# A routed 64-expert kernel: widths of the expert matmuls, skipped tiles, blank rows, loop shape, 12 weight buffers and the order of the first masks

### Which function is being tuned?

```python
# x: (64, 32, 256) f32, 2048 tokens. Layer 0: per-sample channel mixing, then a mixture of 8 low-rank maps
x = x + L0_ffn(L0_cond(x, itok_B_0_7, weights, bias), U, V, W1, b1, W2, b2)
# Layer 1: per-sample linear map, then 64 experts, top 6, each expert takes at most C rows
h = einsum('bsi,bio->bso', x, W[id]) + b[id][:, None, :]
scores = softmax(h @ gate_w.T); topk_w, topk_idx = top_k(scores, 6); topk_w /= topk_w.sum(-1) + 1e-20
C = 2 * ((2048 * 6 + 63) // 64)                      # 384; the mean load of an expert is 192 rows
buf[expert, pos] = h[token]                          # pos < C
g = einsum('ecd,efd->ecf', buf, w_gate)              # F = 176
u = einsum('ecd,efd->ecf', buf, w_up)
eo = einsum('ecf,edf->ecd', silu(g) * u, w_down)
y[token] += eo[expert, pos] * topk_w                 # scatter-add over the six choices
x = x + y + shared_swiglu(h, sh_gate, sh_up, sh_down)   # FS = 352
```

### Which lines change?

Each expert's gate and up run once, on the narrowest of 160, 224, 288 or 384 columns that holds its rows, chosen by nested conditions on the number of rows instead of on a count of thresholds. An expert with at most 128 rows skips the down matmuls of its second tile. The blank rows that fill a tile are no longer added anywhere: the indirect DMA leaves out row numbers over 2047, and the two sums have no spare rows. SyncE and GpSimd run all 64 experts in one loop of eight unrolled steps, and SyncE's look-ahead for filling blank slots is eight. Twelve weight buffers, made of tiles of the earlier stages, replace four: SyncE loads experts 4 to 11 before it waits for the last dispatch. At the start VectorE makes the masks first and then the bias tile itself, and evicts the first mixed rows before it builds the second part of the mixing tile; GpSimd waits until the first part is done before it clears its tiles.

```diff
-UN = 16
+UN = 8
...
-UL = 16
-ULP = 8
-AHEAD = 5
-SIZES = [n * H for n in range(1, CAP // H + 1)]
-
-
-SIZE, UNUSED, LANDED = range(3)
+NW = 12
+UL = 8
+E1 = E + UL
+WIDTHS = [160, 224, 288, CAP]
+
+
+USED, UNUSED, LANDED = range(3)
...
+        slots_d = nc.dram_tensor("slot_rows", [E1 * SPACED, RW], F32).ap()
+        acc = [nc.dram_tensor(f"acc{j}", [N, D], F32).ap() for j in range(2)]
...
+        wt_more = sb("wt_more", [P, 2, D])
+
+        flat = [t[:, :, :].rearrange("p k n -> p (k n)") for t in (h0T, hT, VTs, UTs, x1T, spread, bd, z)]
+        wb = [wb2[:, 0, :], wb2[:, 1, :]] + [t[:, 0:WROW] for t in flat] + [t[:, t.shape[1] // 2:t.shape[1] // 2 + WROW] for t in flat[-2:]]
+        wt_later = [W1s[:, 0, :], W1s[:, 1, :]] + [t[:, :, :].rearrange("p t e -> p (t e)") for t in (Ls, Lm)] + [sa[:, :], sc[:, :], wt_more[:, 0, :], wt_more[:, 1, :]]
+        wt = [wt4[:, i, :] for i in range(UE)] + wt_later
...
-        def by_pieces(eng, size, work, done):
-
-            with eng.If(size > 1):
+        def by_pieces(eng, used, work, done):
+
+            with eng.If(used > P):
                 work(0, P)
-                with eng.If(size > 2):
+                with eng.If(used > P + H):
                     work(1, P)
-                    with eng.If(size > 3):
-                        with eng.If(size > 4):
+                    with eng.If(used > 2 * P):
+                        with eng.If(used > 2 * P + H):
                             work(2, P)
                         with eng.Else():
                             work(2, H)
...
                     work(1, H)
                     eng.sem_inc(done or s_tick, 16)
             with eng.Else():
-                with eng.If(size > 0):
+                with eng.If(used > H):
                     work(0, P)
                 with eng.Else():
                     work(0, H)
                 eng.sem_inc(done or s_tick, 32)
...
+        def all_steps(step):
+
+            for e in range(E):
+                step(e, e, first=e == 0)
+
+        def in_rounds(eng, step):
+
+            with eng.Fori(0, E // UL) as i:
+                for u in range(UL):
+                    step(i * UL + u, u)
...
+            for e in range(UL):
                 fill(e, e)
+            sp.wait_ge(s_wz2, 1)
+            sp.wait_ge(s_mix, DC * G)
+            sp.wait_ge(s_cp, TG * G)
+            for e in range(UE, NW):
+                weights(sp, e, e)
...
+                used = get(USED, e, u)
                 sp.wait_ge(s_unused[u % UN], (16 // UN) * (e - u % UN + UN))
                 sp.sem_inc(s_tick, 1)
-                by_pieces(sp, size, load, s_xg[u % UE])
-
-            def rows_free(e):
+                by_pieces(sp, used, load, s_xg[u % UE])
+
+            def step(e, u):
                 sp.wait_ge(s_xp, 2 * e + 2)
                 sp.wait_ge(s_ids2, 2 * e + 2)
                 sp.sem_inc(s_tick, 1)
-
-            for e in range(UE):
-                loads(e, e)
-            for e in range(3):
-                rows_free(e)
-                loads(e + UE, e + UE)
-
-            def step(e, u):
-                start(e, u)
-                if not (isinstance(e, int) and e >= E - UE - 3):
-                    if not (isinstance(e, int) and e >= E - UE - 3 - AHEAD):
-                        fill(e + UE + 3 + AHEAD, u + UE + 3 + AHEAD)
-                    rows_free(e + 3)
-                    loads(e + UE + 3, u + UE + 3)
-
-            all_steps(sp, step, UL)
+                loads(e, u)
+                fill(e + UL, u + UL)
+
+            in_rounds(sp, step)
...
-            pool.wait_ge(s_fs3, 1)
-            for lo, hi in ((0, BG), (BG, B)):
-                pool.tensor_tensor(bias0[:, lo:hi, :], f_b0[:, lo:hi].unsqueeze(2).to_broadcast([K3, hi - lo, S]),
-                                   fs3[:, :].unsqueeze(1).to_broadcast([K3, hi - lo, S]), ALU.mult).then_inc(s_bias0, 1)
+            pool.wait_ge(s_dve0, 1)
...
+                                            yo[u % UE][0:rows, j, :], None, bounds_check=N - 1, oob_is_err=False, compute_op=ALU.add).then_inc(s_acc[u % 2], 16)
...
-                if not first and not (isinstance(e, int) and e - 1 >= E - UE):
-                    weights(act, e - 1 + UE, (u - 1) % UE)
+                if not first and e - 1 < E - NW:
+                    weights(act, e - 1 + NW, (u - 1) % NW)
...
-            link(v.tensor_scalar(f_b0[:, :], f_b0[:, :], pm[:, 0:1], None, ALU.is_equal))
-            dve.wait_ge(s_wall, 16 * (BT + 1))
-            link(v.tensor_copy(fs3[0:NS0, :], fs_s[:, :]))
-            link(v.tensor_tensor(fsr[:, :], fs_s[:, :], fs3[0:NS0, :], ALU.subtract))
-            link(v.tensor_copy(fs3[QP:QP + NS0, :], fsr[:, :]))
-            link(v.tensor_copy(fs_s[:, :], fs3[QP:QP + NS0, :]))
-            link(v.tensor_tensor(fsr[:, :], fsr[:, :], fs_s[:, :], ALU.subtract))
-            v.tensor_copy(fs3[2 * QP:2 * QP + NS0, :], fsr[:, :]).then_inc(s_fs3, 1)
             for n in range(NS0):
                 last = v.tensor_scalar(maskq[:, n, :], f_q0[:, :], float(n), None, ALU.is_equal)
-            link(last)
-
-            for lo, hi in ((0, TG), (TG, TT)):
+            last = link(v.tensor_scalar(f_b0[:, :], f_b0[:, :], pm[:, 0:1], None, ALU.is_equal))
+            dve.wait_ge(s_wall, 16 * (BT + 1))
+
+            def mixing(lo, hi):
+
                 for n in range(NS0):
                     link(v.copy_predicated(gath0[:, lo:hi, :], maskq[:, n, lo:hi].unsqueeze(2).to_broadcast([P, hi - lo, S]),
                                            wall[:, n, :].unsqueeze(1).to_broadcast([P, hi - lo, S])))
                 for q in range(BT):
                     last = v.tensor_copy(bd[q * S:(q + 1) * S, lo:hi, q * S:(q + 1) * S], gath0[q * S:(q + 1) * S, lo:hi, :])
                 last.then_inc(s_dve0, 1)
+
+            def biases(lo, hi):
+                v.tensor_tensor(bias0[:, lo:hi, :], f_b0[:, lo:hi].unsqueeze(2).to_broadcast([K3, hi - lo, S]),
+                                fs3[:, :].unsqueeze(1).to_broadcast([K3, hi - lo, S]), ALU.mult).then_inc(s_bias0, 1)
+
+            link(v.tensor_copy(fs3[0:NS0, :], fs_s[:, :]))
+            link(v.tensor_tensor(fsr[:, :], fs_s[:, :], fs3[0:NS0, :], ALU.subtract))
+            link(v.tensor_copy(fs3[QP:QP + NS0, :], fsr[:, :]))
+            link(v.tensor_copy(fs_s[:, :], fs3[QP:QP + NS0, :]))
+            link(v.tensor_tensor(fsr[:, :], fsr[:, :], fs_s[:, :], ALU.subtract))
+            link(v.tensor_copy(fs3[2 * QP:2 * QP + NS0, :], fsr[:, :]))
+            biases(0, BG)
+            mixing(0, TG)
             mixed(0)
+            mixing(TG, TT)
+            biases(BG, B)
...
+            v.tensor_scalar(facts[:, USED, 0:E], unused[:, 0:E], 1.0, None, ALU.max).then_inc(s_flags, 1)
             v.tensor_tensor(facts[:, UNUSED, :], unused[:, :], e_off[:, :], ALU.add).then_inc(s_flags, 1)
-            flink(v.tensor_tensor(tiles_f[:, :], more[:, SIZES.index(P), :], more[:, SIZES.index(2 * P), :], ALU.add))
+            v.tensor_scalar(fl[:, :], unused[:, 0:E], P + 0.5, None, ALU.is_ge)
+            flink(v.tensor_scalar(tiles_f[:, :], unused[:, 0:E], 2 * P + 0.5, None, ALU.is_ge))
+            flink(v.tensor_tensor(tiles_f[:, :], tiles_f[:, :], fl[:, :], ALU.add))
...
+            for t in wt_later:
+                last = v.memset(t, 0.0)
+            last.then_inc(s_wz2, 1)
...
-                def gate_up(lo, hi, told):
-
-                    for o, w, m in ((2, g_first, FR), (4, rest, CU + FT), (3, u_first, FR)):
-                        for c in range(DC):
-                            ins = mm(bank[o][0:m, lo:hi], w(b, c), xgT[u % UE][:, c, lo:hi], start=c == 0, stop=c == DC - 1)
-                        if told:
-                            ins.then_inc(s_gu, 1)
-
-                start(e, u)
-                size = get(SIZE, e, u)
-                pe.wait_ge(s_wb[b], (32 // UE) * (e - b + UE))
+                b = u % NW
+
+                used = get(USED, e, u)
+                pe.wait_ge(s_wb[b], 32 * (e // NW + 1))
                 if isinstance(e, int) and e == E - 1:
                     pe.wait_ge(s_xs, e + 1)
                     pe.wait_ge(s_xv, e + 1)
                 if not first:
                     pe.wait_ge(s_hh, 2 * e)
                 pe.sem_inc(s_tick, 1)
-                with pe.If(size > 3):
-                    gate_up(2 * P, CAP, False)
-                with pe.Else():
-                    pe.sem_inc(s_tick, 1)
-                with pe.If(size > 2):
-                    gate_up(0, 2 * P, True)
-                with pe.Else():
-                    gate_up(0, P + H, True)
+
+                def gate_up(n):
+                    for o, w, m in ((2, g_first, FR), (4, rest, CU + FT), (3, u_first, FR)):
+                        for c in range(DC):
+                            ins = mm(bank[o][0:m, 0:n], w(b, c), xgT[u % UE][:, c, 0:n], start=c == 0, stop=c == DC - 1)
+                        ins.then_inc(s_gu, 1)
+
+                def by_widths(widths):
+
```

(112 more changed lines are left out.)

11 lines of the change are left out of this document (3 added, 8 removed).

### What does the profiler show before the change?

The page is one execution under the profiler, slowest core; times in us unless marked ns, Lnnn a source line. Parts: engine busy times, 40 slices in busy tenths (PEclk is TensorE's granted clock), DMA queues, the critical chain, the costliest instruction groups (busy, mean ns, idle before and its releaser), DMA issues.

```text
span 573.6 us, 10601 instructions
## 1 busy us (share of the span) xinstructions
PE 510.2 (89%) x2669; PEld 387.1 (67%) x2669; DVE 306.2 (53%) x809; ACT 189.3 (33%) x398; POOL 301.2 (53%) x251
## 2 busy tenths in 40 slices
PE   0599898998998999799999999999999999999910
PEld 0344535445354555688999888998989999988810
DVE  8822837658378322353455555564556455545425
ACT  0022112221131110243445445554455444545400
POOL 7002005747747676025777665666746465767550
PEclk9899999999999999899999999999999999999975
DMA  6844957849642432467999999998999989999569
GB/s 184 257 148 172 377 168 249 294 141 318 233 147 107 152 113 97 121 167 166 227 213 235 249 241 232 249 258 202 222 257 238 234 199 236 242 208 204 82 154 327
DMA packets 87748, 119.31 MB, mean 208 GB/s; under 512 B 12480, under 2 KB 73648, under 8 KB 87664
## 3 DMA queue, kind: packets, MB, share of 16 engines
q1 hardware_dynamic: 53152, 52.03, 29.8%
q0 software_dynamic: 22032, 32.85, 28.2%
q10 hardware_dynamic: 12480, 33.43, 18.9%
HBM read 78.88 MB, written 39.39 MB: 206 GB/s over the span
## 4 chain that ended last, share of the span: by engine, by line
PE 82%; DVE 11%; DMA 3%; issue 2%; ACT 1%; SPq 1%; POOLq 0%; POOL 0%; DVEq 0%
PE bank L1084 28%; PE bank L1114 10%; PE bank L1115 10%; PE bank L1025 6%; PE bank L1060 5%; PE bank L946 5%; PE bank L896 4%; PE bank L1037 4%; PE bank L967 3%; DVE M L764 2%; DVE OH L759 1%; PE bank L981 1%; DVE sil L672 1%; PE bank L922 1%; DMA cw<-acc 1%
## 5 line engine op out<-in xcount | busy, mean ns | idle before, releaser
L507 POOL DMA_INDIRECT slot_rows<-ctok,sli x96 | 94.7, 987 | 79.6 <-DVE sli L704 49.6
L524 POOL DMA_INDIRECT acc<-sil,sids x64 | 97.3, 1520 | 72.0 <-ACT sil L614 51.0
L524 POOL DMA_INDIRECT acc<-OH,sids x63 | 95.8, 1520 | 62.2 <-ACT OH L614 37.6
L1084 PE MATMUL bank<-xgT,wb 128*128 128x192 f32 (+5 forms) x456 | 86.5, 343 | 2.2 <-issue 2.1
L1115 PE MATMUL bank<-wt,hh 128*128 128x256 f32 x276 | 82.1, 379 | 0.0
L1084 PEld LDWEIGHTS bank<-xgT,wb 128*128 128x128 f32 (+1 forms) x456 | 73.9, 189 | 7.7 <-issue 3.3
L860 DVE TENSOR_TENSOR hh<-sg,bank 48x384 f32<-48x384 f32 x64 | 35.6, 556 | 66.4 <-ACT sg L601 64.3
L1115 PEld LDWEIGHTS bank<-wt,hh 128*128 128x128 f32 x276 | 52.4, 190 | 7.1
L614 ACT ACTIVATE sil<-bank,wcol 128x256 f32<-128x256 f32 x64 | 30.3, 473 | 52.6 <-PE bank L1115 50.4
L614 ACT ACTIVATE OH<-bank,wcol 128x256 f32<-128x256 f32 x64 | 30.3, 473 | 51.4 <-PE bank L1115 51.4
L599 ACT ACTIVATE sg<-bank 128x384 f32<-128x384 f32 x64 | 31.4, 490 | 46.1 <-PE bank L1084 45.7
(11 more groups left out here) (177 smaller groups left out, 695.1 us busy)
## 6 DMA issues: line engine op xcount, KB each, us to landing
cw<-in_cW SPq DMA_DIRECT2D x64, 256.0 KB, 4.1
wb<-in_wblk ACTq DMA_DIRECT2D x30, 496.0 KB
cw<-slot_rows SPq DMA_DIRECT2D x94, 136.0 KB
h0T<-in_wblk ACTq DMA_DIRECT2D x15, 496.0 KB
hT<-in_wblk ACTq DMA_DIRECT2D x15, 496.0 KB
acc<-zrow POOLq DMA_DIRECT2D x2, 2432.0 KB
slot_rows<-blank SPq DMA_DIRECT2D x64, 68.0 KB, 3.8
cw<-acc SPq DMA_DIRECT2D x8, 512.0 KB, 5.9
```

Of the source, the lines that this page charges most:

```text
L507: pool.indirect_dma_start(slots_d, bass.IndirectOffsetOnAxis(sli[:, g % 2, k, t:t + 1], 0), ctok[:, g % 2, t, :], None, bounds_check=SLOTS ...
L524: pool.indirect_dma_start(acc[u % 2], bass.IndirectOffsetOnAxis(sids[0:rows, u % SR, j:j + 1], 0), yo[u % UE][0:rows, j, :], None, compute ...
L1084: ins = mm(bank[o][0:m, lo:hi], w(b, c), xgT[u % UE][:, c, lo:hi], start=c == 0, stop=c == DC - 1)
```

### What were the times without the change?

| What | Value |
|---|---|
| Median of three runs | 577.63 us |
| The profiled execution's own time | 575.31 us |
| Its span in the trace | 573.6 us |
| TensorE matmul busy | 510.2 us (89%) |
| VectorE / ScalarE / GpSimd busy | 306.2 / 189.3 / 301.2 us |
| Chain that ended last, by engine | TensorE 82%, VectorE 11%, DMA 3% |
| DMA moved | 119.31 MB, mean 208 GB/s |
| First matmul starts | 17.34 us |
| First expert's gate and up | 236.26 us |
| Last down matmul | 547.82 us |

### Faster or slower?

Faster: a run takes 2.1% less time than it did.

The changed kernel takes 565.51 us (median of ten runs, 562.58 to 569.08) against 578.22 us for the kernel before on the same chip; the ratio is 0.9785 with a 95% interval of 0.9754 to 0.9817, so 12.7 us or 2.2% faster, and between 1.8 and 2.5% by the interval.

What follows compares the result with a forecast made beforehand. TensorE was taken to set the pace from about 235 us on, with the DMA engines at 0.99 the next limit; 577.6 - 9.5 - 8 - 4 + 5 = 561 us, so 560 was forecast, range 551 to 570.

Steps and rivals of the forecast that it cites:

- The main cause: Expert stage: TensorE sets the pace, busy 99.61 of 100 us between 300 and 400 us, so less matmul work saves time.
- The blank rows and fewer weight loads: DMA's busiest stretch: scatters of blank rows and 8 of 64 weight loads leave it, letting TensorE keep its lead; no separate time.
- The widths: Experts' gate and up: time nearly linear in columns, so narrower matmuls were estimated to save 8 us for the mix.
- The skipped second tiles: Down matmuls: eleven experts skip four matmuls of 256 columns, about 0.9 us each, 9 to 10 us together; 9.5 in the sum.
- 3 us aside: Small experts: VectorE's and ScalarE's unchanged 384-column work comes close to setting the pace, giving back 3 us.
- The start: Kernel's beginning: masks made first shrink from 6.42 us, first matmul about 5 us sooner, about 4 us of gain remaining.
- The early weight loads: Before the expert stage: eight loads run against the last dispatch and precede first row loads on SyncE's queue, costing 2 us.
- The rival of the prediction: Early weights and deeper prefetch crowd DMA at 0.99, transfers land late, TensorE waits; about 582 us, chance of slower 0.03.

### Why was the prediction right, and where its terms were off?

It forecast 560 us, with 551 to 570, against 577.63; measured were 565.51 against 578.22, so the direction and the range were right, and the gain was 12.7 us where 17.6 were forecast. The expert stage below runs from the start of the first gate and up to the end of the last down matmul, in the profiled execution of each kernel.

**The main cause** was named rightly: TensorE sets the pace of the expert stage, and fewer matmul columns and fewer down matmuls shorten it. With the change's expert matmuls put back to the old widths and the second tile always run, and all else of the change kept, the stage took 312.0 us against 312.15 before and 298.9 in the changed kernel, and the kernel 579.99 us at a ratio of 1.001 (0.9982 to 1.0039). So the gain of the stage, 13 us, comes with TensorE's expert matmuls. The rest of the change, the loops, the blank rows and the deeper buffers, gives the stage nothing by itself, though with the faster matmuls kept and four weight buffers instead of twelve the stage was 3.1 us longer. The blank rows and fewer weight loads, which the prediction counted as relief for the DMA, moved its share between 300 and 400 us only from 0.99 to 0.98.

**The widths** were put at 8 us from three durations of the trace and a guessed spread of the experts' rows. The experts at each width, counted in the trace and priced at the chain's 1.95, 2.59 and 3.92 us before and 1.63, 2.27, 2.91 and 3.87 us after, make 156.0 us of gate and up before and 147.5 after, 8.5 us. With the old widths put back alone the stage grew by 10.8 us, as the stalls behind skipped tiles grew too. Time in proportion to columns held from 160 to 384 columns, at 0.85 ns per column and matmul.

**The skipped second tiles** were counted rightly, eleven experts and 44 matmuls, and priced at 9.5 us. With the second tile's matmuls put back alone the kernel took 569.72 us and the stage 302.5, so the skip is worth 3.6 us in the stage. The prediction had set 3 us aside because VectorE and ScalarE would come close to setting the pace. That term should have been about 6 us: when each expert's step is compared with the sum of its matmuls, the changed kernel runs 10.4 us over, the one with the second tile kept 4.7 us and the kernel before 6.1 us, and 6.1 us of the changed kernel's 10.4 lie in the eleven steps behind a skipped tile. And the reason was only half right. VectorE's product was done in time or nearly so. At the expert looked at, it ended at 408.79 us, TensorE's transposes ended at 408.87, and the next matmul started only at 409.45, 0.66 us after the product, because the wait for it stood ahead of two nested conditions. Behind two down tiles this path is nearly covered: with the tile kept, the same expert's matmul came 0.15 us after the transposes. With that one wait moved into the branches, nothing else changed, the stage fell to 293.2 us and the kernel to 557.57 us; the matmul then started 0.05 us after the product. One stall of 1.16 us stayed at another expert, and its cause is open. The Trainium skill ("Advanced Engine Details and Errata", Control Flow Timing) puts a compare-and-branch at about 108 ns. Two of them would make an estimate of 0.22 us by that page; the trace shows 0.66 us for the whole path, so the conditions themselves would be a third of it, and no run here splits the rest.

**The start** was predicted right in mechanism: the masks made first shrink, and the first matmul comes sooner. The eight mask operations fell from 6.42 to 0.71 us once GpSimd wasn't at work beside them, and the first matmul came at 12.00 instead of 17.34 us. The Trainium skill ("SBUF — State Buffer", SBUF: two separate sides) says that GpSimd and some VectorE operations take turns at a shared pair of ports, one holding it for the whole instruction; the trace agrees, at 0.80 us for a mask operation beside GpSimd and 0.09 alone, and no run here separates the ports from another cause. The prediction let 4 us remain; the new start alone in the kernel before gave a ratio of 0.99 (0.987 to 0.993), 5.8 us. In the changed kernel's profiled execution none of it was left after the shared expert. In TensorE's timeline of the changed kernel the same eight matmuls take nearly half as long again in two groups:

```profile
66.20 5.38 PE L895 MATMUL bank<-h0T,VTs 128*128 128x512 f32 x8
...
104.17 5.38 PE L895 MATMUL bank<-h0T,VTs 128*128 128x512 f32 x8
...
142.12 3.68 PE L895 MATMUL bank<-h0T,VTs 128*128 128x512 f32 x8
```

where the kernel before has, in the first two of these groups:

```profile
69.48 3.68 PE L896 MATMUL bank<-h0T,VTs 128*128 128x512 f32 x8
...
105.76 3.68 PE L896 MATMUL bank<-h0T,VTs 128*128 128x512 f32 x8
```

The window view of the changed kernel has the granted clock (third figure from the end) at 0.83 in both stretches, so part of either ran at 1.2 GHz instead of 2.4:

```profile
60.00:70.00 10.00, 9.66 (x38) 4.99 (x37) 8.19 (x28) 1.60 (x3) 0.00 (x0) 0.83 1.03 331
...
100.00:110.00 10.00, 9.66 (x42) 4.96 (x41) 6.46 (x26) 1.01 (x3) 7.56 (x9) 0.83 0.96 315
```

Its clock is also 0.66 from 30 to 40 us, where the kernel before has 0.83 once, from 20 to 30. In five other kernels with this start the lead over the kernel before when the shared expert ended ranged from 0.1 to 3.7 us (229.27 to 232.81 against 232.93), so the loss varies from one profiled execution to the next. Whether some of it belongs to the changed kernel isn't settled.

**The early weight loads** were to cost 2 us; they cost about 2.5, of 3.4 us lost ahead of the stage. From the shared expert's end to the first gate and up it took 6.70 us, against 3.33 before. The windows of 190 to 210 us show the loads, before the change:

```profile
190.00:200.00 10.00, 10.00 (x28) 4.87 (x27) 1.68 (x3) 1.79 (x3) 6.21 (x7) 1.00 0.54 169
200.00:210.00 10.00, 10.00 (x34) 5.74 (x33) 2.66 (x4) 0.60 (x1) 7.56 (x9) 1.00 0.30 111
```

and after it:

```profile
190.00:200.00 10.00, 10.00 (x29) 4.81 (x28) 3.16 (x6) 1.79 (x3) 3.92 (x4) 1.00 0.87 290
200.00:210.00 10.00, 10.00 (x33) 5.81 (x32) 2.66 (x4) 0.60 (x1) 7.60 (x8) 1.00 0.98 356
```

The DMA share rises from 0.54 to 0.87 and from 0.30 to 0.98, GpSimd waits 5.18 us instead of 2.26 for the rows of an earlier group to land before it scatters the last, and TensorE waits for the first expert's rows:

```profile
236.42 0.63 PE L1059 MATMUL bank<-ident,cw 128*128 128x128 f32 x4 [3.39 <-DMA cw<-slot_rows]
```

With four buffers and no early loads the wait was 2.26 us again and the first expert came 4.2 us after the shared expert instead of 6.7; before the change it was 3.3. The kernel still took 565.23 us, as the stage was 3.1 us longer. Twelve buffers thus pay in the stage what they cost ahead of it; most of the loss with four came after the fiftieth expert, and which transfer was late there isn't shown. The last 0.9 us ahead of the stage stays with SyncE's single loop or chance: no run tried the loop alone.

The longer wait goes with more time at half clock. The windows of 230 to 250 us, before the change:

```profile
230.00:240.00 10.00, 7.74 (x35) 6.76 (x34) 3.83 (x11) 1.95 (x4) 0.00 (x0) 0.83 0.53 147
240.00:250.00 10.00, 9.08 (x50) 8.07 (x49) 5.29 (x14) 4.15 (x9) 1.59 (x1) 1.00 0.48 123
```

and after it:

```profile
230.00:240.00 10.00, 4.81 (x23) 3.71 (x23) 2.36 (x7) 0.96 (x2) 0.83 (x1) 0.87 0.32 89
240.00:250.00 10.00, 9.10 (x44) 7.94 (x45) 5.63 (x17) 3.96 (x10) 0.84 (x1) 0.79 0.46 117
```

The clock's loss over the two windows is twice as large (0.34 against 0.17), and it was so in all five profiled kernels in which the first expert came 6.7 to 7.2 us after the shared one; in the three with 3.3 to 4.2 us it was as before the change. In time it costs little, as far as the steps tell: the first expert's step runs 2.9 us over the sum of its matmuls in the kernel before and in the changed one alike.

**The rival of the prediction**, that a DMA share of 0.99 leaves no room and TensorE waits for transfers, is not what happened. The changed kernel's stage runs at a share of 0.98 and 0.93 in its middle and TensorE is busy for 99.3 and 97.2% of it, and its gaps nearly close, to 100.0 and 98.7%, by moving one wait, with all transfers as they were.

**The sum**: 13.25 us from the stage and 5.8 from the start, less 3.4 ahead of the stage, is 15.7 us, 3 more than the 12.7 measured. The executions' granted clock points at the difference: the changed kernel's runs go from 562.58 us at a mean clock of 0.972 to 569.08 at 0.960. Their median clock is 0.9645 against 0.9735 and 0.970 for the kernel before in two other sets of runs. The longer stretch at half clock ahead of the first experts is 0.003 of that by estimate, worked out from the windows above (1.7 us of full clock more lost in 565), and the rest would be 1.4 to 3.4 us by the same estimate. Why the changed kernel is granted the full clock less often elsewhere stays open.

Some misses of the terms cancelled, and that was luck: the start gave 1.8 us more than its term and the widths 0.5 us, while the skipped tiles gave 2.9 us less than their two terms together and the time ahead of the stage cost 1.4 us more.

### What carries over to other kernels?

When work is taken from the engine that sets the pace, look at what that work was covering: here a skipped tile uncovered 0.66 us between a met wait and the first matmul behind two conditions, and over half of the 9.5 us saved went to such stalls. Put the wait that is met last directly ahead of the instruction that needs it, and the conditions, which don't need what it waits for, in front of it; that alone took the stage here from 298.9 to 293.2 us. Loads pulled forward into a stretch whose DMA share looks low still delay whatever transfer another engine waits for there, so price them at that wait: here GpSimd's went from 2.26 to 5.18 us.

### What did the runs show of the hardware that was not expected?

A DMA share of 0.98 to 0.99 over a hundred microseconds did not mean that the transfers were the limit: with TensorE's wait moved into the branches the kernel did the same transfers in a stage 5.7 us shorter, at a share of 0.98 from 300 to 400 us and with TensorE busy throughout.

One instruction stream, the same up to the shared expert but for what waits on transfers, met half clock a different number of times from one kernel's profiled execution to the next, and the shared expert's end moved by 3.6 us (229.39 to 233.02). A single profiled execution can therefore hide a gain of 4 us at the start, as it did here.
